# One table of search steps, written by GpSimd, in place of two written by ScalarE

### What is the reference?

```python
def ffn(x, w_router, w_block):                # B, L, D = 4, 1024, 128
    k = int(L * 0.75)
    scores = einsum('bld,d->bl', x, w_router)
    _, top_idx = top_k(scores, k)
    selected = take_along_axis(x, top_idx[:, :, None], axis=1)
    processed = gelu(einsum('bkd,de->bke', selected, w_block))
    return x.at[batch_idx, top_idx].set(processed)

def attn(x, ...):                             # 16 heads of depth 8
    q = elu(x @ Wq + bq) + 1;  k = elu(x @ Wk + bk) + 1;  v = x @ Wv + bv
    k = k / sqrt(sum(k * k, -1) + 1e-6)       # per head
    y = x + (q @ (k.T @ v)) @ Wo + bo         # per head, no softmax
    return layernorm(y) * gamma + beta

x = x + attn(layernorm(x))
x = x + ffn(layernorm(x))
```

### Which lines change?

GpSimd writes one table, of half the size, in a new function `step_table` between `back_masks` and `roots1(2)`, and ScalarE writes none. To share one table, the rises of the last batch become 2 or 0 where they were 0.5 or -0.5, and its integer constants are made by iotas of their own (seven iotas in place of four).

```diff
-        rise_by = sb("rise_by", [P, len(RISE_KINDS), 3, P], BF16)
+        rise_by = sb("rise_by", [P, 3, P], BF16)
...
             def rank_counts():
-                nc.gpsimd.memset(rise_by[:], 1.0 / LANES).then_inc(steps_zero, 1)
                 nc.gpsimd.iota(lanes_i[:], pattern=[[0, B], [1, LANES]], base=0, channel_multiplier=0)
-                half = LANES * LANES // 2
-                nc.gpsimd.iota(falls_i[:], pattern=[[0, B], [1 - LANES, LANES]], base=half - LANES, channel_multiplier=0)
-                nc.gpsimd.iota(starts_i[:], pattern=[[0, B], [1, LANES]], base=half - LANES, channel_multiplier=0)
-                nc.gpsimd.iota(ends_i[:], pattern=[[0, B], [-1, LANES]], base=LANES // 2 - 1,
-                               channel_multiplier=0).then_inc(counts_set, 1)
+                for bs, up in ((slice(0, SIGNED), LANES // 2), (slice(SIGNED, B), 0)):
+                    n = bs.stop - bs.start
+                    if n:
+                        nc.gpsimd.iota(falls_i[:, bs], ...)
+                        nc.gpsimd.iota(starts_i[:, bs], ...)
+                        last = nc.gpsimd.iota(ends_i[:, bs], ...)
+                last.then_inc(counts_set, 1)
+
+            def step_table():
+
+                link(nc.gpsimd.memset(rise_by[:], 1.0 / LANES))
+                for i, step in enumerate(STEPS):
+                    part, at = SLOTS[i]
+                    last = nc.gpsimd.memset(rise_by[at:at + LANES, part, :], step / 2)
+                last.then_inc(steps_set, 1)
+                pool.wait_ge(steps_set, 1)
...
             back_masks()
+            step_table()
             roots1(2)
...
-            def step_tables(n):
-                act.wait_ge(steps_zero, 1)
-                act.wait_ge(rank_set, 1)
-                for i, step in enumerate(STEPS):
-                    part, at = SLOTS[i]
-                    last = nc.scalar.mul(rise_by[at:at + LANES, n, part, :], ones16[at:at + LANES, :],
-                                         step / 2 if RISE_KINDS[n] == "A" else step)
-                last.then_inc(steps_set, 1)
...
             copy_wv()
-            step_tables(0)
...
             copy_hk(1)
-            step_tables(1)
...
                 nc.vector.tensor_scalar(rise[row:row + LANES, part, l].rearrange("p (b n) -> p b n", b=nb),
                                         counts_of(s, i).unsqueeze(2).to_broadcast([LANES, nb, LANES]), KEEP - 0.5,
-                                        0.5, ALU.is_gt, ALU.subtract).then_inc(rise_done[s], 1)
+                                        2.0, ALU.is_gt, ALU.mult).then_inc(rise_done[s], 1)
```

More of the change, by code:

```diff
@@ L62, in preln_linear_attention_mod_ffn @@
     with ExitStack() as ctx:
-        RISE_KINDS = sorted(set(RISE_BY))
+        SIGNED = RISE_BY.count("A")
+        assert RISE_BY == "A" * SIGNED + "D" * (B - SIGNED)
         def sb(name, shape, dt=F32):
@@ L153, in preln_linear_attention_mod_ffn @@
         counts_set, rows_set, steps_set = sem("counts_set"), sem("rows_set"), sem("steps_set")
-        steps_zero = sem("steps_zero")
         first_stats_done, first_r_done, first_h = sem("first_stats_done"), sem("first_r_done"), sem("first_h")
@@ L392, in rank_counts @@
             def rank_counts():
-                nc.gpsimd.memset(rise_by[:], 1.0 / LANES).then_inc(steps_zero, 1)
                 nc.gpsimd.iota(lanes_i[:], pattern=[[0, B], [1, LANES]], base=0, channel_multiplier=0)
-                half = LANES * LANES // 2
-                nc.gpsimd.iota(falls_i[:], pattern=[[0, B], [1 - LANES, LANES]], base=half - LANES, channel_multiplier=0)
-                nc.gpsimd.iota(starts_i[:], pattern=[[0, B], [1, LANES]], base=half - LANES, channel_multiplier=0)
-                nc.gpsimd.iota(ends_i[:], pattern=[[0, B], [-1, LANES]], base=LANES // 2 - 1,
-                               channel_multiplier=0).then_inc(counts_set, 1)
+                for bs, up in ((slice(0, SIGNED), LANES // 2), (slice(SIGNED, B), 0)):
+                    n = bs.stop - bs.start
+                    if n:
+                        nc.gpsimd.iota(falls_i[:, bs], pattern=[[0, n], [1 - LANES, LANES]], base=LANES * (up - 1),
+                                       channel_multiplier=0)
+                        nc.gpsimd.iota(starts_i[:, bs], pattern=[[0, n], [1, LANES]], base=LANES * (up - 1),
+                                       channel_multiplier=0)
+                        last = nc.gpsimd.iota(ends_i[:, bs], pattern=[[0, n], [-1, LANES]], base=up - 1,
+                                              channel_multiplier=0)
+                last.then_inc(counts_set, 1)
[6 more added lines that the diff above has]
+                pool.wait_ge(steps_set, 1)
             def first_roots(h):
@@ L1425, in move_lanes @@
                 if i == 0:
-                    pe.wait_ge(steps_set, len(RISE_KINDS))
+                    pe.wait_ge(steps_set, 1)
                 part, row = SLOTS[i]
-                k = RISE_KINDS.index(RISE_BY[s])
                 if part == 1:
-                    nc.tensor.matmul(lanes_of(s, i), rise_by[:, k, 0, :], rise[:, 0, l], start=True, stop=False)
-                last = nc.tensor.matmul(lanes_of(s, i), rise_by[0:row + 2 * LANES, k, part, :], rise[0:row + 2 * LANES, part, l],
+                    nc.tensor.matmul(lanes_of(s, i), rise_by[:, 0, :], rise[:, 0, l], start=True, stop=False)
+                last = nc.tensor.matmul(lanes_of(s, i), rise_by[0:row + 2 * LANES, part, :], rise[0:row + 2 * LANES, part, l],
                                         start=(part != 1), stop=True)
```

### What does the profiler show before the change?

How to read it: one execution, slowest core, us unless ns; L and a number is a source line. 1 busy time by engine, 2 the same in 40 slices (tenths; PEclk the granted TensorE clock), 3 DMA queues, 4 the chain that set the end, 5 groups by cost and what they waited for, 6 DMA issues and landing times.

```text
span 86.4 us, 2431 instructions
## 1 busy us (share of the span) xinstructions
PE 76.8 (89%) x791; PEld 64.5 (75%) x791; DVE 74.3 (86%) x255; ACT 72.3 (84%) x253; POOL 55.4 (64%) x108
## 2 busy tenths in 40 slices
PE   4999978999999999999989999999999999977300
PEld 1357635959797998899979999898888888856200
DVE  4369999999999999899895998998979887999970
ACT  5284799999999999998995999767799878799940
POOL 5879686098980837359998898987866994030000
PEclk9999999999999999999999999999999985555555
DMA  0988967930899949400493000070070299949984
GB/s 6 286 249 268 379 238 222 404 106 11 93 141 124 131 50 145 56 0 0 54 145 44 0 8 0 1 124 0 11 119 2 42 175 181 191 117 196 337 313 163
DMA packets 9793, 11.09 MB, mean 128 GB/s; under 512 B 947, under 2 KB 6454, under 8 KB 9782
## 3 DMA queue, kind: packets, MB, share of 16 engines
q0 software_dynamic: 5312, 4.20, 36.3%
q1 hardware_dynamic: 4032, 6.49, 21.9%
q10 hardware_dynamic: 438, 0.26, 1.0%
HBM read 4.66 MB, written 2.10 MB: 78 GB/s over the span
## 4 chain that ended last, share of the span: by engine, by line
ACT 41%; PE 29%; POOL 16%; issue 5%; DVE 4%; DVEq 1%; ACTq 0%; POOLq 0%
ACT norm_sb L697 8%; PE bank L1418 7%; POOL r L445 6%; PE bank L1267 6%; ACT rise_by L678 6%; PE bank L1399 6%; ACT exp_k L596 5%; POOL r L461 5%; ACT k_sb L600 4%; ACT exp_q L592 4%; ACT norm_sb L578 4%; ACT hT L588 3%; PE bank L1431 3%; ACT norm_sb L628 3%; POOL xb_sb L429 2%
## 5 line engine op out<-in xcount | busy, mean ns | idle before, releaser
L697 ACT ACTIVATE norm_sb<-xb_sb,shift,gain 128x128 f32<-128x128 f32 x32 | 13.2, 481 | 0.1
L1376 PE MATMUL bank<-M_sb,qT 128*128 128x128 f32 x64 | 12.5, 277 | 0.0
L1377 PE MATMUL bank<-back,hT 128*128 128x128 f32 x64 | 12.4, 275 | 0.0
L483 POOL DMA_DIRECT2D x_sb<-xb_sb x8 | 7.7, 1298 | 4.7 <-ACT x_sb L652 4.7
L1418 PE MATMUL bank<-ones,reach 128*16 128x1 bf16 x256 | 9.9, 164 | 0.3
L955 DVE SCALAR_TENSOR_TENSOR xb_sb<-bank,r,xb_sb 128x128 f32<-128x128 f32 x32 | 9.0, 342 | 1.3 <-issue 1.3
L652 ACT ACTIVATE x_sb<-bank,r 128x128 f32<-128x128 f32 x32 | 9.6, 369 | 0.2
L1376 PEld LDWEIGHTS bank<-M_sb,qT 128*128 128x128 f32 x64 | 9.7, 192 | 0.0
L628 ACT ACTIVATE norm_sb<-bank 128x128 f32<-128x128 f32 x32 | 8.5, 287 | 1.5 <-PE bank L1377 1.3
L1377 PEld LDWEIGHTS bank<-back,hT 128*128 128x128 f32 x64 | 9.7, 192 | 0.0
L1399 PE MATMUL bank<-wz_c,hT 128*128 128x129 f32 x64 | 9.7, 286 | 0.0
(11 more groups left out here) (151 smaller groups left out, 214.3 us busy)
## 6 DMA issues: line engine op xcount, KB each, us to landing
xb_sb<-in_L_attn_x_dram SPq DMA_DIRECT2D x4, 512.0 KB, 5.0
xb_sb<-beta_sb POOLq DMA_DIRECT2D x4, 512.0 KB, 6.5
x_sb<-xb_sb POOLq DMA_DIRECT2D x8, 256.0 KB, 4.7
x_sb<-in_L_attn_x_dram SPq DMA_DIRECT2D x7, 256.0 KB, 5.8
out_dram<-x_sb SPq DMA_DIRECT2D x7, 256.0 KB, 2.1
x_sb<-in_L_attn_x_dram SPq DMA_DIRECT2D x2, 128.0 KB, 2.7
out_dram<-x_sb SPq DMA_DIRECT2D x1, 128.0 KB, 1.9
out_dram<-x_sb ACTq DMA_DIRECT2D x1, 128.0 KB, 1.9
```

Source lines behind the costliest of these rows:

```text
L697: last = nc.scalar.activation(norm_sb[:, t], xb_sb[:, t], ACT.Identity, bias=shift3[:, t:t + 1], scale=gain3[:, t:t + 1])
L1376: nc.tensor.matmul(o, qT[:, u, t * P:(t + 1) * P], M_sb[:, b], start=True, stop=False)
L1377: last = nc.tensor.matmul(o, hT[:, u, t * P:(t + 1) * P], back[:], start=False, stop=True)
```

### How long did it take before?

| what | value |
|---|---|
| time, median of 3 runs | 88.51 us (88.4 to 88.62) |
| profiled execution, its span | 86.4 us |
| TensorE busy | 76.8 us (89%) |
| VectorE busy | 74.3 us (86%) |
| ScalarE busy | 72.3 us (84%) |
| GpSimd busy | 55.4 us (64%) |
| VectorE busy, 15 to 35 us | 19.47 of 20 us |
| TensorE busy, 15 to 35 us | 20.0 of 20 us |
| ScalarE on rise_by (L678) | 16 operations, median 308 ns, first at 10.5, last at 35.4 us |
| chain that ended last | ScalarE 41%, TensorE 29%, GpSimd 16%, VectorE 4% |

### What did the forecast say?

It took VectorE and TensorE as full after the delayed roots, so a 1.8 us stall (0.4 + 1.2 + 0.2) carries on, partly absorbed later; +0.8 to +1.2 us reaches the end: 89.4 us, range 88.1 to 90.5.

### Faster or slower?

The kernel now needs 2.7% more time.

The changed kernel takes 91.08 us (median of 4 runs, 90.84 to 91.21) against 88.56 us before (median of 4 as well): ratio 1.0273, 95% interval 1.0241 to 1.0305. It is slower by 2.5 us, and outside the range of 88.1 to 90.5.

What follows compares the result with a forecast made beforehand.

Steps and rivals of the forecast that it cites:

- the roots would come late: Roots of group 2 on GpSimd: expected at about 16.3 us, with VectorE, which had no slack, stalling for 1.8 us.
- the stall would be 1.8 us: Memsets ahead of group 2's roots: about 0.4 us for 384 columns, 1.2 for eight small ones, 0.2 for two waits.
- about half of the stall would be taken up: GpSimd's chain after 37.5 us only 0.4 to 0.8 us late, VectorE's idle 1.03 us absorbing the rest; +0.8 to +1.2 remains.
- the rises of 2 or 0 and the extra iotas cost nothing: Last batch's rises keep their operation count; three more iotas fall into idle time; no cost for either.
- The shorter first memset: First memset: 0.35 us shorter, falling into idle time.
- The forecast of the sign: Whole kernel: slower by over 0.3% chance 0.75, within 0.3% 0.09, faster by over 0.3% 0.16.

### Why the time rose by 2.5 us, and where the prediction missed

The main cause is a stall of VectorE. The nine memsets that write the table stand on GpSimd ahead of the roots that VectorE needs for the normalisation of unit 4. They took 2.57 us (12.63 to 15.20 us), VectorE had reached the normalisation with no slack and stood idle for 2.53 us, and from there both VectorE and TensorE are full (busy for 19.47 and 20.0 of the 20 us from 15 to 35 us in the kernel before), so the lag goes on: VectorE's addition of the residual, at 46.97 us before, starts 2.57 us later. Two runs show it from both sides: with the table written behind the roots instead of ahead of them, and all else of the change kept, the kernel took 88.70 us against 88.72 before; with the same nine memsets added to the old kernel at that place and nothing else changed, it took 91.02 us.

Point by point:

- The prediction said that the roots would come late, that VectorE had no slack there and that it would stall for the whole delay. Right: the idle time of 2.53 us names the roots as its end.
- It said that the stall would be 1.8 us. This term was mis-sized: the table took 2.57 us and the stall was 2.53 us. The large memset took 0.49 us (0.4 predicted). The eight small ones were priced at 0.14 us each, 1.2 us in all, by the distance between memsets of the same 128 columns on 128 partitions; on 16 partitions each they followed one another by 0.25 us and took 1.94 us. The mis-sized table is 0.8 us of the miss of 1.7 us.
- It said that about half of the stall would be taken up: GpSimd's idle time at 37.5 us, which hung on squares that ScalarE wrote late, would leave GpSimd's chain only 0.4 to 0.8 us late, and VectorE's idle 1.03 us at 47 us, which hung on that chain, would take up the rest. This is the step that failed in kind, and the other 0.9 us of the miss. The first of these roots were indeed only 0.87 us late in the changed kernel, but the ones behind them 1.56 and 2.25 us, and VectorE's residual 2.57 us; of its idle 1.03 us 0.74 us were still there. With the delay alone in the old kernel all 1.03 us were still there: the root that this idle time waits for came late by as much as VectorE did.
- What the relief of ScalarE is worth was measured by itself: with its sixteen writes left out of the old kernel and no delay anywhere, the kernel took 88.34 us, 0.38 us less than before. The trace of that run tells why it is so little. GpSimd starts the roots at 37.5 us 1.96 us earlier; the next ones need VectorE's statistics, which are not earlier, and 1.27 us are left; the following ones need squares of a TensorE output that is no earlier, and 0.57 us are left. Then a GpSimd operation of usually 0.19 us took 0.60 us and 0.25 us are left at the residual on VectorE. The idle time of an engine is worth only what its next waits do not take back.
- That 0.60 us has a partner in the same trace: VectorE's product of two tiles in SBUF, the on-chip memory, ran from 42.38 to 43.07 us, and GpSimd's operation, started at 42.52, ended at 43.12. The Trainium skill, "SBUF — State Buffer", section "Who interferes with whom", says that a VectorE instruction with two inputs in SBUF contends with a GpSimd instruction that reads SBUF. The trace agrees: in the kernel before, whose rows follow, the product had ended at 43.04 us when GpSimd's operation started at 43.20, and it took 0.19 us.

```profile
42.35 0.69 DVE L916 TENSOR_TENSOR k_sb<-k_sb,k_rnorm 128x512 f32<-128x512 f32 x1
43.20 0.19 POOL L460 TENSOR_SCALAR var<-bn 128x4 f32<-128x4 f32 x1
```

- In the changed kernel not even the 0.38 us of relief are seen: its time and that with the delay alone, 91.08 and 91.02 us, lie within their intervals. Its trace has, ahead of GpSimd's first issue of a transfer, 0.70 us of idle time that nothing in the profile explains, where the old kernel has 0.35 (the rows follow, before and after). The pause is short, 0.34 and 0.35 us, with the delay alone and with half of the small memsets behind the roots, and long, 0.71 us, with the whole table behind the roots; that last kernel is 0.36 us slower than the one with ScalarE's writes left out. That these 0.36 us are what ate the relief is argued and was not tried.

```profile
19.93 1.77 POOL L429 DMA_DIRECT2D xb_sb<-beta_sb  x1 [0.35 <-issue]
22.93 1.77 POOL L442 DMA_DIRECT2D xb_sb<-beta_sb  x1 [0.70 <-issue]
```

- It said that the rises of 2 or 0 and the extra iotas cost nothing. Right: they are in the kernel that took 88.70 us. The shorter first memset and the longer row of iotas together ended 0.4 us earlier (3.33 against 3.76 us), and GpSimd then waited 0.55 us for VectorE's statistics.
- The forecast of the sign was right with 0.75 on slower, and the range ended 0.6 us short of the time.

The times of the three kernels with a delay fit one sum, which was worked out after the runs and not tried by itself: the time that the memsets hold back the roots, less 0.38 us where ScalarE writes no table, plus 0.36 us where the trace has the long pause, less a rest of about 0.2 us, which is fitted. With the delay alone it gives 2.51 - 0.2 = 2.3 us (measured 2.30, 88.72 to 91.02). With half of the small memsets behind the roots it gives 1.65 - 0.38 - 0.2 = 1.1 us (measured 1.05, 88.72 to 89.77). For the changed kernel it gives 2.57 - 0.38 + 0.36 - 0.2 = 2.35 us (measured 2.36 against the same 88.72). So about a tenth of the delay was taken up later, and not half of it. With intervals of 0.2 to 0.4 us to either side the terms are no more exact than that, and what makes the pause long or short stays open.

### What carries over to other kernels?

Work moved to an engine with idle time costs nothing only where that idle time lies: look at what stands right behind the new place in the engine's order and who waits for it, not at the busy share (GpSimd was at 64%; moving the same nine memsets by one function call is the difference between 91.1 and 88.7 us). What a relieved engine gives back is found by following its next three or four consumers one by one in the timeline; here 5 us of ScalarE work were worth 0.38 us, though every one of the sixteen writes stood in the chain that ended last (6% of the span): a share of that chain was no measure of the gain.

### What did the runs show of the hardware?

- GpSimd memsets of 128 bf16 columns on 128 partitions started 0.14 us apart, those on 16 partitions 0.25 us apart, with about the same duration each (0.20 and 0.21 us): an eighth of the partitions was slower in a row, not faster. The chain of the changed kernel shows 0.04 us between two of the small ones where the wide ones overlap; no run here tells why.
- A memset of 384 columns took 0.42 to 0.49 us, of 768 columns 0.74 us.
- A GpSimd operation of 0.19 us took 0.60 us when it started beside a VectorE product with both inputs in SBUF, and ended 0.05 us behind it. This is from the run with ScalarE's writes left out; the same pair stands in the changed kernel (0.60 us from 45.34 us, beside a product from 45.20 to 45.89 us).
